# 8 bit codes from the output conversion of ScalarE's Relu, and another order in the last gate/up unit

**Trace summary.** One profiled execution on the slowest core, in us unless ns is written; L12 is line 12 of the kernel. 1 busy time (PEld: TensorE's weight loads), 2 busy tenths in 40 slices (PEclk: granted clock), 3 DMA queues, 4 the chain that ended last, 5 costly groups with the idle time before them and its releaser, 6 DMA issues.

```text
span 831.2 us, 10358 instructions
## 1 busy us (share of the span) xinstructions
PE 732.3 (88%) x3468; PEld 333.9 (40%) x3473; DVE 566.5 (68%) x974; ACT 318.5 (38%) x390; POOL 345.2 (42%) x206
## 2 busy tenths in 40 slices
PE   0589201999999999999999999999799999999998
PEld 0134101454444444444444444444344444444443
DVE  4668869985375757575757576735989888878600
ACT  2799973435243434343434343431221211121100
POOL 1544856769275748575757575830000000000000
PEclk9999655999999999999999999999999999999999
DMA  8920497437579797979797979764239474444510
GB/s 302 306 101 1 140 266 175 78 78 156 160 170 221 169 222 136 237 159 230 158 229 162 219 169 246 147 146 161 56 106 246 127 187 115 133 126 119 104 42 25
DMA packets 228885, 131.56 MB, mean 158 GB/s; under 512 B 201713, under 2 KB 212977, under 8 KB 227825
## 3 DMA queue, kind: packets, MB, share of 16 engines
q1 hardware_dynamic: 228848, 131.12, 64.4%
HBM read 61.88 MB, written 19.66 MB: 98 GB/s over the span
## 4 chain that ended last, share of the span: by engine, by line
PE 74%; DVE 9%; ACT 5%; DMA 4%; POOL 3%; issue 3%; SPq 2%; DVEq 0%; ACTq 0%
PE acc L1286 46%; PE acc L1340 27%; DMA big<-in_ctx_dram 2%; POOL big L727 1%; DVE big L1551 1%; ACT big L855 1%; PE acc L1233 1%; POOL big L738 1%; POOL h_in L733 1%; ACT big L863 1%; DMA wbuf_all<-in_L_ffn_w_up_dram 1%; ACT hm L892 1%; DVE h_in L1806 1%; DMA x_d<-big 1%; SPq L346 0%
## 5 line engine op out<-in xcount | busy, mean ns | idle before, releaser
L1286 PE MATMUL acc<-mid 128*128 128x512 f16 x1920 | 415.1, 379 | 0.0
L1286 PEld LDWEIGHTS acc<-mid 128*128 128x128 f16 x1920 | 187.9, 98 | 226.1
L1340 PE MATMUL acc<-big,mid 128*128 128x512 f16 x1040 | 226.8, 382 | 4.8 <-DVE h_out L1574 4.8
L817 POOL TENSOR_TENSOR h_in<-wbuf_all,h_in 128x1024 f16<-128x1024 f32 (+1 forms) x56 | 114.5, 2044 | 99.1 <-ACT h_in L1125 99.0
L1340 PEld LDWEIGHTS acc<-big,mid 128*128 128x128 f16 x1040 | 102.2, 98 | 129.5 <-issue 8.3
L707 POOL TENSOR_TENSOR wbuf_all<-wbuf_all,w_inv 128x1024 f32<-128x1024 f32 (+1 forms) x67 | 125.3, 1875 | 41.3 <-DVE w_inv L1464 41.3
L1574 DVE SCALAR_TENSOR_TENSOR h_out<-acc,gs,silu 128x256 f32<-128x256 f32 (+1 forms) x88 | 41.6, 472 | 103.8 <-ACT silu L958 76.0
L1458 DVE TENSOR_REDUCE tb<-wbuf_all 128x64 f32<-128x1024 f32 (+1 forms) x67 | 78.9, 1177 | 48.3 <-DMA wbuf_all<-in_L_ffn_w_gate_dram 22.4
L914 ACT ACTIVATE wbuf_all<-wbuf_all 128x1024 f32<-128x1024 f32 (+1 forms) x67 | 68.2, 1017 | 82.2 <-POOL wbuf_all L707 81.5
L1125 ACT ACTIVATE h_in<-wbuf_all 128x1024 f16<-128x1024 f32 (+1 forms) x56 | 57.0, 1018 | 104.4 <-DVE wbuf_all L1470 104.4
L1470 DVE SCALAR_TENSOR_TENSOR wbuf_all<-wbuf_all,tb 128x1024 f32<-128x1024 f32 (+1 forms) x56 | 65.2, 1164 | 0.3 <-issue 0.2
(11 more groups left out here) (162 smaller groups left out, 581.7 us busy)
## 6 DMA issues: line engine op xcount, KB each, us to landing
h_in<-h_d SPq DMA_DIRECT2D x8, 1376.0 KB, 6.9
wbuf_all<-in_L_ffn_w_gate_dram SPq DMA_DIRECT2D x21, 512.0 KB, 4.3
wbuf_all<-in_L_ffn_w_up_dram SPq DMA_DIRECT2D x21, 512.0 KB, 4.4
h_d<-h_out SPq DMA_DIRECT2D x80, 128.0 KB, 3.5
big<-in_ctx_dram SPq DMA_DIRECT2D x16, 512.0 KB, 10.0
wbuf_all<-in_L_ffn_w_down_dram SPq DMA_DIRECT2D x16, 512.0 KB, 4.5
big<-in_x_dram SPq DMA_DIRECT2D x8, 512.0 KB, 7.0
x_d<-big SPq DMA_DIRECT2D x8, 512.0 KB, 5.0
```

What stands on the lines that cost most here:

```text
L817: last = pool.tensor_tensor(nat[s % 4][:, H:H + cols], wbuf[:, s % 4, 0:cols], nat[s % 4][:, 0:cols], ALU.subtract)
L1286: last = pe.matmul(acc[m % 4][:, 0:cols], left[:, k, s * P:(s + 1) * P], w[:, right, k, 0:cols], start=(k == 0 and left is a_hi and right ...
L1340: last = pe.matmul(acc[2 * i + hf][:], left[:, k - ks.start, :], right[:, k, hf * MW:(hf + 1) * MW], start=(k == 0 and left is hi and righ ...
```

**Timings so far.**

| what | value |
|---|---|
| median of 3 runs | 830.54 us (830.38 to 832.5) |
| profiled execution | 833.02 us, span 831.2 us |
| TensorE matmul busy | 732.3 us, 88% of the span |
| VectorE busy | 566.5 us, 68% |
| ScalarE busy | 318.5 us, 38% |
| GpSimd busy | 345.2 us, 42% |

**Computes.**

```python
def fake_quant(x, scale, zp):                       # 8 bit codes
    q = jnp.clip(jnp.round(x / scale + zp), 0.0, 255.0)
    return (q - zp) * scale

# scale of both 8/255, zero point of both 128
x = x + tanh(g_xattn) * matmul(fake_quant(layernorm(x), s1, z1), fake_quant(ctx, s2, z2))

# blocks of 16: fp8 codes for activations (the last 128 columns twice), int4 codes for weights
A, g = quant_act(layernorm(x), ri_in, 128)
h = silu(A @ quant_w(w_gate).T * g) * (A @ quant_w(w_up).T * g)
Am, gm = quant_act(h, ri_mid, 128)
y = x + tanh(g_ffn) * (Am @ quant_w(w_down).T * gm)
```

**Modification.** Relu of ScalarE now writes unsigned 8 bit codes into small buffers (two for context, two for x), and the conversion of the output to that type does the rounding and the upper bound. The rounding pass of ScalarE over x (round_x) and the clipping pass of VectorE over the context (clip_ctx) are gone. GpSimd and VectorE subtract the zero point from the codes. A context load waits for the Relu that read its buffer, no more for GpSimd. In the last gate/up unit the h tiles come earlier in the lists of VectorE and ScalarE, relative to the half-tile steps, and the store of h tile 5 comes ahead of the second turn.

```diff
         aT = big[:, 2 * NT * H:2 * NT * H + NT * H // 2].bitcast(BF16).rearrange("p (k r) -> p k r", k=KT)
         col_term = big[:, 2 * NT * H + NT * H // 2:2 * NT * H + NT * H // 2 + B * H // 2].bitcast(F16).rearrange("p (b h) -> p b h", b=B)
+        o = 2 * NT * H + NT * H // 2 + B * H // 2
+        ctx_int = big[:, o:o + H // 2].bitcast(U8).rearrange("p (i n) -> p i n", i=2)
+        x_int = big[:, o + H // 2:o + H].bitcast(U8).rearrange("p (i n) -> p i n", i=2)
         wd_hi = big[:, 0:DK * H // 2].bitcast(F16).rearrange("p (k n) -> p k n", k=DK)
         wd_lo = big[:, DK * H // 2:DK * H].bitcast(F16).rearrange("p (k n) -> p k n", k=DK)
...
                 if c >= CTX_BUFS:
-                    sp.wait_ge(ctx_quant, c - CTX_BUFS + 1)
+                    sp.wait_ge(ctx_affine, c - CTX_BUFS + 1)
                 sp.dma_start(ctx_buf[c % CTX_BUFS], ctx_d[c]).then_inc(ctx_loaded[c % CTX_BUFS], 16)
             load_x(0)
...
             store_last(3)
             turn_half(0, 0)
             store_last(4)
+            store_last(5)
             turn_half(0, 1)
             sp.wait_ge(h_stored[0], 16 * (NU * NT // 2 + 2))
             load_tile(2, 0)
-            store_last(5)
             store_last(6)
             store_last(7)
             turn_half(1, 0)
...
             def shift_ctx(c):
-                pool.wait_ge(ctx_clip, c + 1)
-                pool.tensor_scalar(ctxq[:, c, :], ctx_buf[c % CTX_BUFS], nmrz[:, 1:2], 1.0, ALU.add, ALU.mult).then_inc(ctx_quant, 1)
+                pool.wait_ge(ctx_affine, c + 1)
+                pool.tensor_scalar(ctxq[:, c, :], ctx_int[:, c % 2, :], nrz[:, 1:2], 1.0, ALU.add, ALU.mult).then_inc(ctx_quant, 1)
             def scale(n, b, rows=P, cols=H):
...
                 w = ctx_buf[c % CTX_BUFS]
                 act.wait_ge(ctx_loaded[c % CTX_BUFS], 16 * (c // CTX_BUFS) + 16)
-                act.activation(w, w, ACT.Relu, bias=prm[:, 3:4], scale=pinv[:, 1:2]).then_inc(ctx_affine, 1)
+                if c >= 2:
+
+                    act.wait_ge(ctx_quant, c - 1)
+                act.activation(ctx_int[:, c % 2, :], w, ACT.Relu, bias=prm[:, 3:4], scale=pinv[:, 1:2]).then_inc(ctx_affine, 1)
             def relu_x(t):
...
                 if t >= 2:
                     act.wait_ge(a_quant, t - 1)
-                act.activation(xn_all[:, t % 2, :], x_all[:, t, :], ACT.Relu, bias=ln_add[:, t:t + 1],
+                act.activation(x_int[:, t % 2, :], x_all[:, t, :], ACT.Relu, bias=ln_add[:, t:t + 1],
                                scale=ln_mul[:, t:t + 1]).then_inc(x_affine, 1)
-
-            def round_x(t):
-
-                w = xn_all[:, t % 2, :]
-                act.wait_ge(x_affine, t + 1)
-                act.activation(w, w, ACT.Copy, bias=MAGIC).then_inc(x_round, 1)
             def aT_out(t):
...
             relu_ctx(5)
             relu_x(0)
             relu_ctx(6)
-            round_x(0)
             relu_ctx(7)
             relu_x(1)
             relu_ctx(8)
-            round_x(1)
             relu_ctx(9)
             aT_out(0)
             relu_ctx(10)
...
             relu_ctx(11)
             relu_x(2)
             relu_ctx(12)
-            round_x(2)
             relu_ctx(13)
             root(2, slice(4, NT))
             relu_ctx(14)
             relu_x(3)
             relu_ctx(15)
-            round_x(3)
             square_x1(0)
             aT_out(2)
             square_x1(1)
             relu_x(4)
-            round_x(4)
             relu_x(5)
-            round_x(5)
             relu_x(6)
             aT_out(3)
             col_out(1)
             aT_out(4)
-            round_x(6)
             aT_out(5)
             square_x1(2)
             relu_x(7)
-            round_x(7)
             round_w(0, 1)
             square_x1(3)
             whole_w(0)
...
             silu_unit(UNITS_D, 0)
             silu_unit(UNITS_D, 1)
             silu_unit(UNITS_D, 2)
+            silu_unit(UNITS_D, 3)
             magic_h(0)
-            silu_unit(UNITS_D, 3)
+            silu_unit(UNITS_D, 4)
             hi_h(0)
             magic_h(1)
-            silu_unit(UNITS_D, 4)
+            silu_unit(UNITS_D, 5)
             hi_h(1)
             magic_h(2)
-            silu_unit(UNITS_D, 5)
+            silu_unit(UNITS_D, 6)
+            silu_unit(UNITS_D, 7)
             hi_h(2)
             magic_h(3)
-            silu_unit(UNITS_D, 6)
             hi_h(3)
-            silu_unit(UNITS_D, 7)
             magic_h(4)
             for n in range(4, 2 * NT):
                 hi_h(n)
...
                 dve.wait_ge(x_loaded[t], 16)
                 return stats(t)
-            def clip_ctx(c):
-
-                w = ctx_buf[c % CTX_BUFS]
-                dve.wait_ge(ctx_affine, c + 1)
-                dve.tensor_scalar(w, w, 255.0, MAGIC, ALU.min, ALU.add).then_inc(ctx_clip, 1)
-
             def quantise_x(t):
-                dve.wait_ge(x_round, t + 1)
+                dve.wait_ge(x_affine, t + 1)
                 if t >= 2:
                     dve.wait_ge(a_turned, t - 1)
-                dve.tensor_scalar(a_nat[t % 2], xn_all[:, t % 2, :], MAGIC + 255.0, mrz[:, 0:1], ALU.min, ALU.subtract).then_inc(a_quant, 1)
+                dve.tensor_scalar(a_nat[t % 2], x_int[:, t % 2, :], nrz[:, 0:1], None, ALU.add).then_inc(a_quant, 1)
             def make_x1(t):
...
             step(dve.tensor_scalar(zc[:], z, 0.0, 255.0, ALU.max, ALU.min))
             step(dve.tensor_scalar(rz[:], zc[:], MAGIC, MAGIC, ALU.add, ALU.subtract))
             dve.tensor_tensor(fz[:], rz[:], z, ALU.subtract)
-            step(dve.tensor_scalar(mrz[:], rz[:], MAGIC, None, ALU.add))
-            step(dve.tensor_scalar(nmrz[:], mrz[:], -1.0, None, ALU.mult))
+            step(dve.tensor_scalar(nrz[:], rz[:], -1.0, None, ALU.mult))
             dve.wait_ge(tanh_done, 1)
             step(dve.tensor_tensor(tt[:, 0:1], tt[:, 4:5], th[:, 0:1], ALU.mult))
             dve.tensor_scalar(tt[:, 3:4], fz[:, 0:1], 1.0 / COL, None, ALU.mult)
...
             step(first_stats(3))
             first_stats(4)
             first_stats(5)
-            clip_ctx(0)
             dve.wait_ge(idx_loaded, 32)
             dve.wait_ge(consts_made, 1)
             nm = I // 64
...
             dve.tensor_reduce(nfl[:, 0:1], neq[:, 0:8], AX_X, ALU.max).then_inc(flag_step, 1)
             dve.tensor_reduce(nfl[0:64, 1:2], neq[0:64, 8:8 + nm], AX_X, ALU.max).then_inc(flag_step, 1)
             aggregate(slice(0, 4))
-            clip_ctx(1)
             dve.wait_ge(flag_step, 5)
             dve.tensor_reduce(nall[:, 0:1], acc[3][:, 0:2 * P], AX_X, ALU.max)
             step(dve.tensor_reduce(nall[:, 1:2], acc[3][:, P:2 * P], AX_X, ALU.max))
             dve.tensor_copy(flag[:], nall[:]).then_inc(flags_ready, 1)
-            clip_ctx(2)
             layernorm(1, slice(0, 4), tt[:, 5:6], prm[:, 1:2])
-            clip_ctx(3)
             first_stats(6)
-            clip_ctx(4)
             step(first_stats(7))
-            clip_ctx(5)
             aggregate(slice(4, NT))
-            clip_ctx(6)
             quantise_x(0)
-            clip_ctx(7)
             dve.wait_ge(flags_ready, 1)
             in_moved = dve.value_load(flag[0:1, 0:1], min_val=0, max_val=1)
             quantise_x(1)
-            clip_ctx(8)
-            clip_ctx(9)
-            clip_ctx(10)
             col_lo(0)
-            clip_ctx(11)
-            clip_ctx(12)
             quantise_x(2)
             make_x1(0)
-            clip_ctx(13)
             layernorm(2, slice(4, NT), tt[:, 5:6], prm[:, 1:2])
             make_x1(1)
-            clip_ctx(14)
             quantise_x(3)
-            clip_ctx(15)
             quantise_x(4)
             make_x1(2)
             quantise_x(5)
...
             dve.wait_ge(nat_lo, UNITS_D * UNIT_PIECES + PIECE_LOOP)
             last_h(2)
             row_scales(1)
+            last_h(3)
             keep_h_outliers(0)
             start_half(0)
-            last_h(3)
             end_half(0)
             start_half(1)
             lo_h(0)
             last_h(4)
+            last_h(5)
             end_half(1)
             keep_h_outliers(1)
             start_half(2)
             lo_h(1)
-            last_h(5)
+            last_h(6)
+            last_h(7)
             end_half(2)
             start_half(3)
             lo_h(2)
-            last_h(6)
             end_half(3)
             lo_h(3)
-            last_h(7)
             for t in range(2, NT):
                 row_scales(t)
                 keep_h_outliers(t)
```

More of the change, by code:

```diff
@@ L12 @@
 I32 = mybir.dt.int32
+U8 = mybir.dt.uint8
 ALU = mybir.AluOpType
@@ L148, in gated_block @@
         fz = sb("fz", [P, 2], F32)
-        mrz = sb("mrz", [P, 2], F32)
-        nmrz = sb("nmrz", [P, 2], F32)
+        nrz = sb("nrz", [P, 2], F32)
         x_sum = sb("x_sum", [P, NT, 2], F32)
@@ L206, in gated_block @@
         ctx_affine = sem("ctx_affine")
-        ctx_clip = sem("ctx_clip")
         ctx_quant = sem("ctx_quant")
@@ L214, in gated_block @@
```

(1 more changed line is left out.)

**Estimate beforehand.** TensorE was taken as the limit from about 190 us on, so gains come only in the opening and where TensorE stands still later: 830.5 - 6.7 (opening, 5.7 and 1) - 4.8 (wait) = 819.0 us, range 814 to 825.

**Effect.** Run time went down by 1.6%.

The changed kernel takes 817.61 us (median of 4 runs, 816.76 to 818.77) against 830.46 us before: 12.85 us less, ratio 0.9841, 95% interval 0.982 to 0.9863. The profiled execution has a span of 817.0 us (818.77 us of time); that of before has 831.2 us (833.02 us of time). Both were slower than the medians, by 1.2 and 2.6 us, so the spans differ by more than the medians do.

A forecast was written before the change was run, and what follows sets the result against it.

The forecast's parts named there:

- The wait in the last unit: Last gate/up unit: TensorE's 4.8 us wait for an h tile ahead of the down product should vanish, saving 4.8 us.
- The rounding passes: Opening, ScalarE busy from 41.66 to 77.81 us: six of eight passes, 0.95 us each, go, saving 5.7 us.
- The earlier loads: Opening: without the first clip ahead of the flag, later loads start some 3 us sooner, counted as 1 us.
- The rival: Opening: GpSimd's shift, 1.24 us a tile, takes twice that from 8 bit codes and paces ScalarE: 832 us; slower 0.03.

**Why the prediction was right, and which terms were not.**

The main cause of the outcome is two separate gains of nearly equal size: TensorE no longer waits ahead of the down product, and the opening ends sooner. With the order of the last unit alone the kernel took 823.82 us against 830.82 us, 7.0 us less; with the 8 bit codes alone it took 824.0 us, 6.8 us less. The whole change took 817.61 us. The prediction, 819.0 us in a range of 814 to 825 us, had both places right, but each of its three terms was off. Two were too small and one too large, so that it is in part luck that the sum came within 1.4 us.

- The wait in the last unit. The prediction said that TensorE's wait of 4.8 us ahead of the down product would vanish, and that the steps pushed back had slack. Both held: with the order alone the wait is gone, and no other wait came. The term was mis-sized, as it stopped at the end of the wait. With the wait, the granted clock was 0.76 in it and 0.75 in the 9 us behind it, between TensorE's two levels, and the 1040 down matmuls took 226.84 us; without it the clock stayed at 1.00 and they took 224.63 us. The five profiles that kept the wait show 225.97 to 227.40 us, the three without it 224.63 us each. So the wait was worth about 4.8 + 2.2 = 7.0 us, what the run with the order alone measured. The Trainium skill says in "TensorE: Matmul & The Clock Gate", Part 1, that the clock is gated by how busy the array has been recently, with states of 1.2 and 2.4 GHz. The trace agrees in that the clock fell around the one wait, at a mean of 0.75, and was back at 1.00 from 610 us.
- The rounding passes. The prediction counted six passes of 0.95 us as 5.7 us, because ScalarE had almost no gap between 41.66 and 77.81 us. With the 8 bit codes of x alone, without the passes, the kernel gained only 2.7 us (828.08 us), and the stretch shrank by 3.2 us, from 36.15 to 32.93 us. The step that failed is the overlap: ScalarE was taken to be the only limit of that stretch. Freed of the passes, it waited 1.87 us for GpSimd's scaled weights, 0.34 us for VectorE and 0.25 us for a tile turned by TensorE.
- The earlier loads. The prediction counted 1 us, because memory moved 302 and 306 GB/s in the first two slices of the page. Those slices are 20.8 us long and hid a hole: from 24 to 28 us only 197 GB/s moved, with 407 just before, and 370 in the kernel after. The prediction took the flag (a small result of VectorE that SyncE waits for before it issues the weight loads) to be what holds the loads back. When the flag was made late again in the changed kernel, the time rose to 821.3 us, so the earlier loads are worth 3.0 to 4.5 us there. But the flag was one of two gates. Just ahead of it in SyncE's list, the load of the seventh context tile waited for GpSimd to give back its buffer; the change lets it wait for ScalarE only. From the start of the first Relu of the context, the first weight load was issued after 7.65 us before, 6.21 us with only the flag early, 7.66 us with only the buffer early, and 4.27 us with both. The Trainium skill gives 435 GB/s as the ceiling of the ports into SBUF in "DMA: Bandwidth & Descriptors", section "Where 436 GB/s comes from". The 410 GB/s of full stretches here lie under it.
- The rival. GpSimd's shift did not take twice as long from 8 bit codes: it took 1.15 us in place of 1.24 us in the mean, and 1.12 us in the median both times. It did not pace ScalarE, none of whose waits in the opening was for it.

Left open: the early flag alone, in the kernel before, gave 0 to 2.5 us (830.2 us against 830.82 us), though in its profiled execution the context tile that ScalarE waits for at 41.66 us came 3.6 us sooner. The second gate makes a small gain likely, but does not say how much. The codes of x and of the context alone, 2.7 and 2.4 us, sum to less than both, 6.8 us, by an amount that the intervals cover. And the profiles show TensorE's clock in a place that the prediction did not count: behind a wait of about 2 us in the first gate/up units, 24 matmuls took 5.75 us before and 5.76 us with the order alone, and 4.07 us in the six other profiles. What these 1.7 us are worth in the timed runs was not isolated.

**What to carry to other kernels.**

Price a wait of TensorE by its length and by the clock behind it: here 4.8 us idle cost 7.0 us. Do not read free memory from a mean over a long slice: cut the stretch into pieces of a few us and look for the hole, then for every step that gates the queue behind it: here a flag and, just ahead of it, a buffer that came free late. When work is taken off an engine that looks saturated, ask which engine it will wait for next, since here only about half of the time taken off came out.

**What the runs showed of the hardware.**

- The conversion to 8 bits cost nothing on ScalarE: the Relu over 128 x 1024 took 1236 ns with uint8 out and 1240 ns with fp32 out. On GpSimd the median shift took 1117 ns from uint8 and 1121 ns from fp32 (mean 1151 and 1240 ns, with single ones of up to 1640 and 2074 ns).
- The clock also fell in the faster opening: TensorE waited 3.88 us until 39.20 us in the kernel after, its granted clock was 0.50 from 40 to 44 us (1.2 GHz), and 16 matmuls took 6.17 us, where the next 16 took 3.62 us.
- A wait did not bring the lower clock every time. In the first gate/up units, 24 matmuls behind a wait of 2.08 us before and 1.99 us with the order alone took 5.75 and 5.76 us at a granted clock of 0.70; with the codes alone they took 4.07 us at 1.00, behind a wait of 2.06 us.
